# Local attention: values projected with tokens on the partitions, two heads at a time

### What is the reference?

```python
x = layernorm(x)                                   # over the 256 features
q = (x @ Wq).reshape(B, nb, WIN, HK, HD)...        # 16 heads, 4 per key head; HD 128, WIN 64, nb = 8 blocks
k = (x @ Wk).reshape(B, nb, WIN, HK, HD)
v = (x @ Wv).reshape(B, nb, WIN, HK, HD)
k_prev = jnp.concatenate([jnp.zeros_like(k[:, :1]), k[:, :-1]], axis=1)
v_prev = jnp.concatenate([jnp.zeros_like(v[:, :1]), v[:, :-1]], axis=1)
kcat = jnp.concatenate([k_prev, k], axis=2)
vcat = jnp.concatenate([v_prev, v], axis=2)
r, c = jnp.arange(WIN)[:, None], jnp.arange(2 * WIN)[None, :]
allowed = jnp.where(c < WIN, c > r, c - WIN <= r)  # the first block sees no previous one
scores = jnp.einsum('bnqhrd,bnkhd->bnhrqk', q, kcat) * scale
attn = jax.nn.softmax(jnp.where(allowed, scores, NEG), axis=-1)
out = jnp.einsum('bnhrqk,bnkhd->bnqhrd', attn, vcat)
x = x + out.reshape(B, T, H * HD) @ Wo
```

### Which lines change?

The two jobs per head that transpose the values are gone. Values of a pair of heads are projected in two jobs (`v0`, `v1`) with the tokens on the partitions: the normalised tokens are the stationary operand, 256 columns (128 for each of two heads) the moving one. That gives the windows of odd blocks; GpSimd copies halves of them into the windows of even blocks (multiplied by ones), for the next pair of heads during the last two steps of heads 1 and 3, and for the first pair ahead of the steps. The keys are laid out by parity of their block, and the mask of even blocks has its two halves exchanged. The order of the jobs, of the weight pieces and the portions in which jobs are run are new.

```diff
-    per_head = ["v", "q0", "w0", "q1", "w1", "q2", "k", "q3"]
-    jobs = [("x", k) for k in range(KD)] + [(n, h) for h in range(NKV) for n in per_head]
+    per_head = [["v0", "k", "v1", "q0", "q1", "q2", "q3"], ["q0", "q1", "k", "q2", "q3"]]
+    jobs = [("x", k) for k in range(KD)] + [(n, h) for h in range(NKV) for n in per_head[h % 2]]
     NJ = len(jobs)
-    los = [sum(name != "v" for name, _ in jobs[:i]) for i in range(NJ + 1)]
-    NLO = los[-1]
-    HEAD = len(per_head)
+    NLO = NJ
+    first_of = [jobs.index((per_head[h % 2][0], h)) for h in range(NKV)] + [NJ]
+    V_BUF = [0, 1, 0, 2]
...
-        if h + 1 < NKV:
-            cut = [0, 1, 2, 3, 4, 5, 6, 8, 8]
-            todo = [(0, KD + HEAD * (h + 1) + i) for i in range(HEAD)]
+        if h == 0:
+            cut = [0, 1, 1, 2, 3, 3, 4, 5, 5]
+            todo = [(0, i) for i in range(first_of[1], first_of[2])]
+        elif h == 1:
+            cut = [0, 0, 0, 1, 2, 3, 4, 6, 7]
+            todo = [(0, i) for i in range(first_of[2], first_of[3])]
+        elif h == 2:
+            cut = [0, 1, 1, 2, 3, 3, 4, 5, 5]
+            todo = [(0, i) for i in range(first_of[3], NJ)]
         else:
-            cut = [1, 2, 2, 3, 5, 7, 8, 10, 10]
-            todo = [(1, i) for i in range(KD + HEAD)]
+            cut = [1, 2, 2, 3, 4, 5, 6, 8, 9]
+            todo = [(1, i) for i in range(first_of[1])]
         first = [(1, 0)] if (h, t) == (NKV - 2, NT - 1) else []
         return [todo[cut[2 * t]:cut[2 * t + 1]], todo[cut[2 * t + 1]:cut[2 * t + 2]] + first]
...
-        kT = [mem.sb(f"kT_{c}", [P, 2, WIN + L], F32R) for c in "hl"]
-        vT = mem.sb("vT", [P, WIN + L], F32)
-        V = [mem.sb(f"V_{c}", [P, 2, NT * BLK, HD], F32R) for c in "hl"]
+        HALF_K = NT + 1
+        kT = [mem.sb(f"kT_{c}", [P, 4 * HALF_K - 1, WIN], F32R) for c in "hl"]
+        V = [mem.sb(f"V_{c}", [P, 3, NT * BLK, HD], F32R) for c in "hl"]
...
-        pieces = [(h, n) for h in range(NKV) for n in ("kv", "q", "o")]
+        pieces = [(h + a, n) for h in range(0, NKV, 2) for a, n in ((0, "kv"), (1, "kv"), (0, "q"), (0, "o"), (1, "q"), (1, "o"))]
         EARLY = 5
...
+        def own_keys(c, h):
+            n = h % 2 * (2 * HALF_K - 1)
+            return kT[c][:, n:n + 2 * HALF_K, :].rearrange("p (q t) c -> p q t c", q=2)[:, :, 0:NT, :]
+        def window_keys(c, h, n):
+            first, step = h % 2 * (2 * HALF_K - 1) + n // 2, HALF_K - 1 + n % 2
+            return kT[c][:, first:first + step + 1:step, :]
+        def own_values(c, h, half):
+            step = V_BUF[h + 1] - V_BUF[h]
+            return V[c][:, V_BUF[h]:V_BUF[h + 1] + 1:step, BLK * 2 * half + 1:BLK * 2 * (half + 1):BLK, :]
...
             for c in range(2):
                 for i in range(2):
-                    nc.gpsimd.memset(f32(kT[c][:, i, 0:WIN]), 0.0).then_inc(s["const"], 1)
-            nc.gpsimd.memset(vT[:, 0:WIN], 0.0).then_inc(s["const"], 1)
+                    nc.gpsimd.memset(f32(kT[c][:, i * (2 * HALF_K - 1) + NT, :]), 0.0).then_inc(s["const"], 1)
+            pool.wait_ge(s["const"], 4)
+            for c in range(2):
+                own.link(nc.gpsimd.memset(f32(V[c][WIN:P, :, 0, :]), 0.0))
             nc.gpsimd.tensor_copy(ident_b[:, :], ident[:, :]).then_inc(s["const"], 1)
-            for i in range(2):
+            for i in range(3):
                 weight_lo(i)
+            def values_of_even_blocks(b, h, half, c):
+                pool.wait_ge(s["jl"] if c else s["jh"], NJ * b + jobs.index((f"v{half}", h)) + 1)
+                step = V_BUF[h + 1] - V_BUF[h]
+                bufs = slice(V_BUF[h], V_BUF[h + 1] + 1, step)
+                n = BLK * 2 * half
+                last = n + 2 * BLK if half == 0 else n + BLK
+                done = 4 * NKV * b + 4 * h + 4 * half + 2 * c
+                for i, (part, to, of) in enumerate(((slice(0, WIN), slice(n, n + 2 * BLK, BLK), slice(n + 1, n + 2 * BLK, BLK)),
+                                                    (slice(WIN, P), slice(n + BLK, last + 1, BLK), slice(n + 1, last, BLK)))):
+                    nc.gpsimd.tensor_tensor(V[c][part, bufs, to, :], f32(V[c][part, bufs, of, :]),
+                                            ones[part, 0:1].unsqueeze(2).unsqueeze(3).to_broadcast([WIN, 2, len(range(n + 1, of.stop, BLK)), HD]), ALU.mult
+                                            ).then_inc(s["vd"], 1)
+                    pool.wait_ge(s["vd"], done + i + 1)
...
             own.link(nc.gpsimd.tensor_copy(mask[WIN:P, 1], zeros[WIN:P, :, :, :]))
+            for i in range(2):
+                there = slice((1 - i) * WIN, (2 - i) * WIN)
+                own.link(nc.gpsimd.tensor_copy(zeros[:, 0, :, i * WIN:(i + 1) * WIN], mask[:, 1, 0, :, there]))
+            own.link(nc.gpsimd.tensor_copy(mask[:, 1, 0], zeros[:, 0]))
             own.link(nc.gpsimd.memset(zeros[:, :, :, :], 0.0))
             own.link(nc.gpsimd.tensor_copy(mask[:, 0], mask[:, 1]))
-            nc.gpsimd.memset(mask[:, 0, 0, :, 0:WIN], NEG).then_inc(s["const"], 1)
-            for i in range(2, EARLY):
+            nc.gpsimd.memset(mask[:, 0, 0, :, WIN:], NEG).then_inc(s["const"], 1)
+            pool.wait_ge(s["const"], 6)
+            for half in range(2):
+                for c in range(2):
+                    values_of_even_blocks(0, 0, half, c)
+            for i in range(3, EARLY):
                 weight_lo(i)
+            def copies(b, h, t):
+                if h % 2 == 0 or t < 2 or is_last(b) and h == NKV - 1:
+                    return []
+                return [(b + (h + 1) // NKV, ((h + 1) % NKV, t - 2, c)) for c in range(2)]
...
@@ -1344,6 +1400,10 @@
                         nc.gpsimd.tensor_tensor(E[:, t % 2, :, :], E[:, t % 2, :, :],
                                                 inverse[:, t % 2, :].unsqueeze(2).to_broadcast([P, BLK * PAIRS, KEYS]),
                                                 ALU.mult).then_inc(s["pn"], 1)
+                        if copies(b, h, t):
+                            pool.wait_ge(s["pn"], g + 1)
+                        for c, i in copies(b, h, t):
+                            values_of_even_blocks(c, *i)
...
@@ -1365,12 +1425,9 @@
                 if name == "x":
                     dst, src = xt[0][:, h, :], bank
                 elif name == "k":
-                    dst, src = kT[0][:, h % 2, WIN:], bank
-                elif name == "v":
-                    dst, src = vT[:, WIN:], bank
-                elif name[0] == "w":
-                    n = int(name[1:]) * NT
-                    dst, src = V[0][:, h % 2, n:n + NT, :], bank.rearrange("p (n d) -> p n d", d=HD)
+                    dst, src = own_keys(0, h), bank.rearrange("p (t q c) -> p q t c", q=2, c=WIN)
+                elif name[0] == "v":
+                    dst, src = own_values(0, h, int(name[1:])), bank.rearrange("p (t f d) -> p f t d", f=2, d=HD)
...
             weight_hi(0)
-            after = {1: [1], 3: [2], 5: [3], 9: [4]}
-            for i in range(KD + HEAD):
+            weight_hi(1)
+            after = {1: [2], 3: [3], 6: [4]}
+            for i in range(first_of[1]):
                 job_hi(0, i)
                 for n in after.get(i, ()):
...
             def sequence(b):
...
-                v_hi = KD + HEAD * h + 1 if name[0] == "w" else 0
-                x_lo = KD if name[0] in "kvq" else 0
-                wait(pe, s["jh"], NJ * b + max(i - 1, v_hi))
-                wait(pe, s["jl"], NLO * b + max(los[i - 1] if i else -1, x_lo))
+                wait(pe, s["jh"], NJ * b + i - 1)
+                wait(pe, s["jl"], NLO * b + (i - 1 if name == "x" else max(i - 1, KD)))
...
-                elif name[0] == "w":
-                    if is_first(b) and h == 0:
-                        pe.wait_ge(s["const"], 6)
-                    for j in range(NT):
-                        n = int(name[1:]) * NT + j
-                        ins = nc.tensor.transpose(bank[:, j * P:(j + 1) * P], vT[:, n * WIN:n * WIN + KEYS], ident[:, :])
+                elif name[0] == "v":
+                    if is_first(b):
+                        pe.wait_ge(s["wlo"], pieces.index((h + 1, "kv")) + 1)
+                    for j in range(2):
+                        tile = 2 * int(name[1:]) + j
+                        ins = split3(bank[:, j * 2 * HD:(j + 1) * 2 * HD], lambda a, k: xt[a][:, k, tile * P:(tile + 1) * P],
+                                     lambda c, k: w["kv"][c][:, h:h + 2, 1, k, :], KD)
                 else:
                     if is_first(b):
-                        pe.wait_ge(s["wlo"], 3 * h + (2 if name[0] == "q" else 1))
+                        pe.wait_ge(s["wlo"], pieces.index((h, "q" if name[0] == "q" else "kv")) + 1)
...
-                done = KD + HEAD * (h + 1)
-                pe.wait_ge(s["jl"], NLO * b + los[done])
+                pe.wait_ge(s["jl"], NLO * b + first_of[h + 1])
                 wait(pe, s["ex"], g - 1)
                 if is_first(b) and h == t == 0:
-                    pe.wait_ge(s["const"], 7)
```

(48 more changed lines are left out.)

### What does the profiler show before the change?

One profiled execution on the slowest core, in us unless ns is written; L12 is line 12 of the kernel. 1 busy time (PEld: TensorE's weight loads), 2 busy tenths in 40 slices (PEclk: granted clock), 3 DMA queues, 4 the chain that ended last, 5 costly groups with the idle time before them and its releaser, 6 DMA issues. The chain is left out here.

```text
span 1514.5 us, 22991 instructions
## 1 busy us (share of the span) xinstructions
PE 1326.2 (88%) x7960; PEld 1025.0 (68%) x7996; DVE 923.5 (61%) x1817; ACT 691.4 (46%) x1580; POOL 678.9 (45%) x586
## 2 busy tenths in 40 slices
PE   5799848999999999975979659889999999999898
PEld 5699733444444443455879637668889889999777
DVE  6365667766666666544956857545655545555465
ACT  3354424544445445422435224356555545555553
POOL 5556445966756756436545264453111111111153
PEclk9999958999999999985989969899999999999999
DMA  7355030000000000025244130121000000000101
GB/s 278 113 180 184 29 87 1 1 1 1 1 1 1 1 1 1 1 103 180 81 146 146 47 122 1 35 70 36 1 2 1 2 1 1 1 1 2 67 15 42
DMA packets 51272, 75.09 MB, mean 50 GB/s; under 512 B 4032, under 2 KB 42080, under 8 KB 51168
## 3 DMA queue, kind: packets, MB, share of 16 engines
q1 hardware_dynamic: 48096, 65.30, 13.1%
q0 software_dynamic: 3072, 8.39, 1.7%
HBM read 57.17 MB, written 16.52 MB: 49 GB/s over the span
## 5 line engine op out<-in xcount | busy, mean ns | idle before, releaser
L855 POOL TENSOR_TENSOR gqa_PS<-gqa_PT 128x512 f32<-128x512 f32 x128 | 160.5, 1276 | 150.2 <-ACT gqa_PT L916 92.2
L1344 POOL TENSOR_TENSOR win_E<-win_E,win_inverse 128x512 f32<-128x512 f32 x64 | 66.6, 1040 | 296.5 <-DVE win_inverse L1467 296.5
L959 DVE TENSOR_REDUCE gqa_M<-gqa_A_ps 128x2 f32<-128x1024 f32 x126 | 153.1, 1215 | 68.8 <-PE gqa_A_ps L1107 68.4
L916 ACT ACTIVATE gqa_PT<-gqa_ring 128x512 f32<-128x512 f32 x256 | 139.1, 601 | 89.6 <-PE gqa_ring L1115 83.0
L1382 ACT ACTIVATE win_E<-win_S_ps,win_negmax 128x128 f32<-128x128 f32 x256 | 90.4, 365 | 117.4 <-DVE win_negmax L1463 117.3
L1126 PE MATMUL gqa_V_ps<-gqa_PT,gqa_V 128*64 128x512 f32 x512 | 128.5, 623 | 6.2 <-DVE gqa_sumT L969 4.8
L285 POOL TENSOR_TENSOR moe_wi_l<-moe_wi_raw,moe_wi_h 128x2048 fp32r<-128x2048 f32 x16 | 74.3, 4643 | 124.8 <-ACT moe_wi_h L319 124.7
L460 DVE CAST moe_h_h<-moe_hg 128x320 fp32r<-128x320 f32 x128 | 67.0, 524 | 79.6 <-ACT moe_hg L336 79.4
L1761 POOL TENSOR_TENSOR ffn_f_l<-ffn_f,ffn_f_h 128x512 fp32r<-128x512 f32 x48 | 62.4, 1301 | 83.1 <-ACT ffn_f_h L1784 83.1
L562 PE MATMUL moe_bank<-moe_h_h,moe_wo_h 128*128 128x320 f32 x256 | 83.4, 326 | 6.9 <-DVE moe_h_l L461 6.9
L336 ACT ACTIVATE moe_hg<-moe_bank 128x320 f32<-128x320 f32 x128 | 56.0, 437 | 72.3 <-PE moe_bank L551 71.5
(11 more groups left out here) (283 smaller groups left out, 3915.0 us busy)
## 6 DMA issues: line engine op xcount, KB each, us to landing
moe_wi_raw<-in_L_ffn_wi SPq DMA_DIRECT2D x16, 1024.0 KB, 5.4
moe_wo_raw<-in_L_ffn_wo SPq DMA_DIRECT2D x16, 1024.0 KB, 8.1
moe_xg<-slots SPq DMA_DIRECT2D x16, 256.0 KB, 7.7
expert_rows<-moe_ys SPq DMA_DIRECT2D x16, 256.0 KB, 2.2
slots<-moe_h_l SPq DMA_DIRECT2D x5, 512.0 KB, 8.8
all_X<-in_L_attn_x SPq DMA_DIRECT2D x4, 512.0 KB, 5.6
win_raw<-in_L_attn_Wo SPq DMA_DIRECT2D x8, 256.0 KB, 2.9
win_raw<-in_L_attn_Wq SPq DMA_DIRECT2D x6, 256.0 KB, 2.9
```

The source lines that it names most:

```text
L855: nc.gpsimd.tensor_tensor(PS[:, i, f, :], PT[:, f, 2 * i, :], PT[:, f, 2 * i + 1, :], ALU.add).then_inc(s["add"], 1)
L916: nc.scalar.activation(PT[:, f, k, :], ring[:, bank_of("S", g, k, f), :], ACT.Exp, scale=SCALE).then_inc(s["ex"], 1)
L959: nc.vector.tensor_reduce(M[:, j, p, :], first_scores(g, j)[:, :, 0:L], AX.X, ALU.max).then_inc(s["mx"], 1)
L1344: nc.gpsimd.tensor_tensor(E[:, t % 2, :, :], E[:, t % 2, :, :], inverse[:, t % 2, :].unsqueeze(2).to_broadcast([P, BLK * PAIRS, KEYS]), AL ...
```

### What were the times without the change?

| | us |
|---|---|
| median of 3 runs (lowest to highest) | 1519.66 (1518.89 to 1523.02) |
| the profiled execution, its own time | 1516.27 |
| its span in the profile | 1514.5 |
| TensorE busy in the span | 1326.2 (88%) |
| VectorE, ScalarE, GpSimd busy | 923.5, 691.4, 678.9 |
| local attention: first to last matmul of the phase | 976.0 to about 1424 |

### Faster or slower?

New time over old: 1.0078, so slower.

| | before | after |
|---|---|---|
| median us of five executions (lowest to highest) | 1519.15 (1518.18 to 1523.02) | 1529.98 (1529.54 to 1535.76) |
| profiled execution: time, span | 1516.27, 1514.5 | 1533.35, 1531.6 |
| local attention, first transpose to the next phase's first transpose | 975.98 to 1426.20: 450.2 | 973.41 to 1439.90: 466.5 |

The change makes the kernel slower: the ratio is 1.0078, with a 95% interval of 1.0055 to 1.0101. 16.3 us of the 17.1 us are in the local attention; the phases ahead of it were 2.6 us shorter, and the feed-forward phase behind it 3.4 us longer, in this one execution.

A forecast was written before the change was run, and what follows sets the result against it. TensorE was taken to set the pace in window attention, busy 103.65 of 104 us. Terms -13 + 9 + 1 + 7 + 2 = +6 us gave 1526 us, range 1514 to 1537.

The forecast's parts named there:

- The saving: Window attention, TensorE: removing 32 jobs of four 128x128 transposes, some 0.4 us each with weight loads, gains 13 us.
- the shorter lists of ScalarE and VectorE: Window attention: only TensorE time counts, so less work on ScalarE and VectorE is worth nothing by itself.
- The value jobs: Value matmuls on TensorE: columns stay the same, 24 of 256 instead of 12 of 512 per head pair; nothing counted.
- The boundary waits: Heads 1 and 3, last query job ahead of next head's scores: about 1.4 us, 7 times, one on loop's pause; 9 us.
- The start: GpSimd's queue delays the second query piece to about 1006: 6 to 8 us lost, perhaps 2 us more at lower clock.
- The step without a job: First step of head 1, left without a job: short enough to add about 1 us in all.
- The sum: Whole kernel: -13 + 9 + 1 + 7 + 2 = +6 us.
- The rival: Start's delay absorbed, boundary waits overlap other work, most of 13 us remains: about 1510 us; faster was given 0.19.

### Why was the prediction right in direction and range, and too small in one term?

The kernel became slower, 1529.98 us against 1519.15 us; forecast were 1526 us, and a range of 1514 to 1537.

**The main cause.** The change loses to the order of its work, not to the amount. At seven head boundaries, where TensorE goes on to the next key head, the last query job stands directly ahead of the scores that need it, and TensorE waits 1.4 to 2.0 us each time for ScalarE and VectorE (10.6 us together) and then in four cases runs a step at half clock (1.5 us each). With the jobs ahead of these boundaries one portion earlier the kernel took 1518.16 us, 11.8 us less. With nothing but the late query put into the kernel before, that one took 1525.8 us against 1518.13 us, though it has no value copies. The second cause is the start, where GpSimd does eight value copies ahead of a weight piece that TensorE needs: a wait of 9.27 us. With these copies behind the first two normalisings the kernel took 1524.89 us, 5.1 us less; with both moves 1508.56 us, 9.6 us faster than the kernel before.

**The saving, the transposes of the values that TensorE no longer does: -13 us forecast, about 12 us measured.** From start to start, the 32 transposes of a sequence's values took 3.0 us in each of the two middle sequences of the kernel before, so 12 us in four. TensorE was the limit there, busy for 103.65 of 104 us. With both waits moved away 9.6 us of gain are left in the medians; the one profile of that kernel shows 7.3 us of it in the last three sequences, where a new wait for the tokens' low part takes 3.9 us, and a first sequence that is still 4.2 us longer. That the shorter lists of ScalarE and VectorE are worth nothing by themselves was argued from TensorE's share, and no run tests it alone.

**The value jobs, the same columns in matmuls of 256 instead of 512: nothing forecast, next to nothing measured.** Twelve matmuls of 256 columns took 1.44 us from start to start, six of 512 columns 1.40 us, so some 0.6 us in all 16 jobs.

**The boundary waits: 9 us forecast, about 15 us measured in the profiled execution. This is the step that was too small.** The wait itself was sized rightly, 1.42 us against about 1.4 us, and so were their number, seven, and the one that falls on the loop's pause, where the kernel before stands for 1.4 us anyway (six waits of 1.4 us make 8.4 us, which was entered as 9). What the sum left out here is the clock: it counted a fall only for the start. At one of these boundaries the granted clock is 1.00 for 2 us after a wait of 1.42 us and then 0.52 for 3.5 us, and the step behind the wait lasts 7.08 us in place of 5.53 us. Four such steps are 4 x 1.54 = 6.2 us on top of 10.6 - 1.4 = 9.2 us. The Trainium skill tells of such changes in "TensorE: Matmul & The Clock Gate", section "A second HAM failure mode: psum-queue depth-cycling": in a bf16 kernel, brief but frequent idling between groups of matmuls makes the clock change back and forth between half and full rate, and throughput suffers. The trace agrees in the two levels, 0.52 and 1.00 within one step; here, though, the waits lie 53 to 58 us apart. When a wait is followed by the half clock is not settled: four of six comparable waits were in the changed kernel, two of six in it with the first copies moved, and two of six in the kernel before with the same late query.

**The start: 6 to 8 us and 2 us of clock forecast, 9.27 us of waiting and 1.3 us of clock in the first job measured.** The queue was read rightly: masks done at 992.4 (forecast about 994), copies 8.0 us (7.5), the query piece at 1005.2 (about 1006). TensorE arrived earlier than the estimate assumed, at 996.1, and so waited longer. The Trainium skill states in "TensorE: Matmul & The Clock Gate", section "Architectural detail: the array is 16× 32×32, not 1× 128×128", that each core of GpSimd takes its work strictly first in, first out. The trace agrees: the query piece's high part was there at 991.44, and its subtraction began at 1002.85, behind everything ahead of it in the program. What the forecast did not name is that the same queue held ScalarE's first exponentials for 9.32 us, as a weight piece in it still read the buffer that they write.

**The step without a job: 1 us forecast, 2.3 us measured** (seven waits of 0.26 to 0.43 us, after the first step of heads 1 and 3, which has no job or only a light one).

**The sum.** In the two profiled executions -12 + 15.4 + 9.3 + 1.3 + 2.3 make 16.3 us, and local attention grew by 16.3 us. That the two agree so closely is in part luck: five small waits at the other head boundaries (2.0 us, 0.6 us before), which the forecast had not counted, and 2.0 us less waiting for the softmax weights' low part about cancel. The medians lie only 10.8 us apart; how many of the four clock falls a middling execution has is not recorded.

**The rival, that the delay at the start is absorbed and the boundary waits overlap with other work (1510 us),** did not come true for the kernel as changed. Its number is near what the same work takes in another order: with both waits moved away, 1508.56 us.

What stays open: the profiled execution of the changed kernel was 3.4 us longer in the feed-forward phase behind the local attention. In the six profiles that phase took 88.3 to 91.7 us, in no order that follows the edits.

### What carries over to other kernels?

When work is taken off the engine that sets the pace, the order of what is left is part of the change: list for each consumer which producer now stands directly ahead of it, and price the hand-over (here one copy, one subtraction, 1.42 us). Give the last producer of a stage at least as much other work behind it on the pacing engine as its hand-over takes; giving two job lists one portion more of lead took away 11.8 us, about as much as the loss. An engine that is free in the steady part need not be free at the start: look at what its queue holds while the stage starts. Here eight copies, moved behind the first two normalisings together with the earlier jobs, made a loss of 10.8 us a gain of 9.6 us.

### What did the runs show of the hardware that was not expected?

An idle time of TensorE of only 1.42 us was followed, 2 us after its end, by 3.5 us at a granted clock of 0.52; the step behind it took 7.08 us in place of 5.53 us, so that wait and clock together cost about 3.0 us. The same wait left the clock at 1.00 in other places of the same execution. In three profiled kernels with such waits (1.4 to 2.1 us) the half clock followed 8 of 18; in the two kernels with the jobs earlier one such wait each is left (0.65 and 1.45 us), and none of their twelve steps at the same places was drawn out.
